# Expert tiles written plainly into a table of two rows per node and merged by pairs, in a graph layer with a mixture of experts

**Profile.** The page is one execution under the profiler, slowest core; times in us unless marked ns, Lnnn a source line. Parts: engine busy times, 40 slices in busy tenths (PEclk is TensorE's granted clock), DMA queues, the critical chain, the costliest instruction groups (busy, mean ns, idle before and its releaser), DMA issues.

```text
span 1393.6 us, 21109 instructions
## 1 busy us (share of the span) xinstructions
PE 1103.1 (79%) x6086; PEld 967.7 (69%) x6087; DVE 802.8 (58%) x2598; ACT 425.1 (31%) x794; POOL 1028.8 (74%) x1040
## 2 busy tenths in 40 slices
PE   0378999999969678778776977877787778788888
PEld 0268888989858567667666866766676667676777
DVE  6956766776756646546546545655565445544334
ACT  5502323233323223323332322323232324122222
POOL 6577777777777777777777777777777767777751
PEclk9889999999989989889888988998999989999999
DMA  9776666667465565655656565655656666687663
GB/s 334 242 232 220 194 183 186 189 211 219 138 179 173 137 183 161 190 147 149 195 148 191 156 185 146 192 149 161 181 151 177 161 169 179 180 203 198 180 163 92
DMA packets 149747, 251.81 MB, mean 181 GB/s; under 512 B 25088, under 2 KB 86784, under 8 KB 149504
## 3 DMA queue, kind: packets, MB, share of 16 engines
q0 software_dynamic: 55536, 126.90, 35.3%
q1 hardware_dynamic: 90832, 120.25, 27.2%
q10 hardware_dynamic: 3264, 3.28, 0.7%
HBM read 212.09 MB, written 38.24 MB: 180 GB/s over the span
## 4 chain that ended last, share of the span: by engine, by line
PE 71%; issue 13%; DVE 11%; POOL 2%; DMA 1%; ACT 1%; DVEq 1%; SPq 0%; POOLq 0%; ACTq 0%
PE bank L828 27%; PE bank L904 15%; PE bank L930 11%; PE bank L938 4%; PE bank L816 4%; PE bank L857 3%; PE bank L859 3%; DVE agg L1177 2%; DVE onehot L1118 2%; POOL ring L584 1%; ACT heap L689 1%; PE bank L954 1%; DMA heap<-in_x 1%; PE bank L965 1%; DVE heap L1294 1%
## 5 line engine op out<-in xcount | busy, mean ns | idle before, releaser
L584 POOL DMA_INDIRECT ring<-feature_table,src_sb x768 | 750.7, 977 | 245.8 <-issue 230.5
L828 PE MATMUL bank<-ring,onehot 128*128 128x257 f32 x1568 | 443.4, 433 | 258.5 <-issue 194.9
L828 PEld LDWEIGHTS bank<-ring,onehot 128*128 128x128 f32 x1568 | 330.9, 216 | 331.8 <-issue 258.3
L1177 DVE SCALAR_TENSOR_TENSOR agg<-bank,in_first,agg 128x257 f32 x196 | 94.6, 483 | 263.1 <-PE bank L828 206.7
L904 PE MATMUL bank<-row_t,heap 128*128 128x128 f32 x1520 | 194.2, 283 | 0.0
L1294 DVE TENSOR_TENSOR heap<-bank,b_sb 128x512 f32<-128x512 f32 x127 | 87.7, 690 | 178.2 <-PE bank L904 134.2
L904 PEld LDWEIGHTS bank<-row_t,heap 128*128 128x128 f32 x1520 | 188.8, 202 | 0.5
L930 PE MATMUL bank<-heap 128*128 x760 | 184.1, 386 | 4.3 <-DVE y_out L1303 2.3
L744 ACT ACTIVATE row_t<-bank,gb_sb 128x128 f32<-128x128 f32 x190 | 76.7, 454 | 332.0 <-PE bank L816 330.0
L751 ACT ACTIVATE heap<-heap 128x512 f32<-128x512 f32 x127 | 80.0, 630 | 299.2 <-DVE heap L1294 299.1
L930 PEld LDWEIGHTS bank<-heap 128*128 128x128 f32 x760 | 140.6, 193 | 21.6 <-issue 5.0
(11 more groups left out here) (162 smaller groups left out, 1216.2 us busy)
## 6 DMA issues: line engine op xcount, KB each, us to landing
heap<-in_w SPq DMA_DIRECT2D x270, 256.0 KB
ring<-feature_table,src_sb POOLq DMA_INDIRECT x768
row<-expert_rows SPq DMA_DIRECT2D x95, 129.0 KB, 4.2
xf<-in_x SPq DMA_DIRECT2D x49, 128.0 KB, 3.5
ff<-feature_table SPq DMA_DIRECT2D x49, 128.0 KB, 4.3
out<-xf SPq DMA_DIRECT2D x45, 128.0 KB, 1.7
feature_table<-heap SPq DMA_DIRECT2D x6, 896.0 KB, 5.8
heap<-in_w SPq DMA_DIRECT2D x4, 1024.0 KB, 5.7
```

What stands on the lines that cost most here:

```text
L584: pool.indirect_dma_start(ring[:, q * GT + i, 0:D], None, x if t < RAW else table, bass.IndirectOffsetOnAxis(src_sb[:, k:k + 1], 0)).then_ ...
L828: last = pe.matmul(bank[t % 2][:, 0:D + 1], onehot[:, q, i, :], ring[:, q * GT + i, :], start=(i == 0), stop=(i == GT - 1))
L1177: last = dve.scalar_tensor_tensor(out=a, in0=bank[t % 2][:, 0:D + 1], scalar=mask[:, g:g + 1], in1=a, op0=ALU.mult, op1=ALU.add)
```

**Old kernel.**

| what | value |
|---|---|
| median of 3 runs | 1391.26 us |
| the profiled execution's own time | 1395.36 us |
| its span | 1393.6 us |
| TensorE matmul busy | 1103.1 us (79%) |
| VectorE busy | 802.8 us (58%) |
| ScalarE busy | 425.1 us (31%) |
| GpSimd busy | 1028.8 us (74%) |
| gathers on GpSimd, 768 | 750.7 us, 977 ns each |
| accumulating tile stores on GpSimd, 95 | 78.7 + 77.3 us, 1.64 us each |
| mean granted clock of TensorE | 0.918 |

**Task.**

```python
def layernorm(x): ...                       # over the 256 features
# graph layer
feat = layernorm(x)
agg  = segment_sum(feat[src], dst)          # 100,000 gathered rows
deg  = segment_sum(1, dst)
x    = x + feat @ W_self + agg / max(deg, 1) @ W_neigh + b
# two of eight experts for each node
xn     = layernorm(x) * gamma + beta
top, i = top_k(xn @ W_r + b_r, 2);  w = softmax(top)
y      = sum over the two: w * (gelu(xn @ W1[e] + b1[e]) @ W2[e] + b2[e])
out    = x + y
```

**Change tried.** Each node has two rows of its own in a new table, `node_rows`, one for each of its two experts. The node number that travels with a row in an expert's list becomes the number of such a row. A tile's weighted rows are written there by a plain indirect transfer, which waits for the last but one. The blocks' own values stay in SBUF, in the places of their sums (`agg`). A merge of a block loads its pairs of rows, adds the two, adds the block's value and stores the sum to the output. 25 blocks are merged in the stage, in slots that follow from a list of claims (by the time that the tiles of list c are written, the blocks up to m are complete), which VectorE verifies in the run; 19 are merged at the end, with GpSimd for the first addition. Full tiles are handed out so that an expert with several fresh ones gives all but one first. Loads of the last block's `W1` move from SyncE's queue to ScalarE's, and padding rows go to 16 tiles of empty rows.

```diff
+MERGE_CLAIMS = ((28, 12), (32, 16), (36, 20), (40, 24), (42, 28), (46, 32))
+MERGE_BUFFERS = 10
+MERGE_BEHIND = 6
...
+    merges = []
+    at = 0
+    for n, upto in (*MERGE_CLAIMS, (NB - 2, NB - 2)):
+        c = [n for n, _ in lists].index(n)
+        at = max(at, tile_at["add"][lists[c][1] - 1] + 4)
+        for m in range(len(merges) and merges[-1][0] + 1, upto + 1):
+            if m not in DENSE_BLOCKS:
+                merges.append((m, c, at if c < len(lists) - 1 and at < NG else None))
+                at += 2
...
# SyncE
-                for n in routed_in(t, "store"):
-                    store_x1(main, n, NB - 1 - n)
+                for i in merges_in(t, -1):
+                    store_merged(i)
+                for i in merges_in(t, 2):
+                    load_pair(i)
...
-            for e in range(NE):
-                load_w1(e)
+            for i in range(STAGE_MERGES, len(merges) + MERGE_BEHIND):
+                if i < len(merges):
+                    load_pair(i)
+                if i >= STAGE_MERGES + MERGE_BEHIND:
+                    store_merged(i - MERGE_BEHIND)
+            def load_pair(i):
+                n, c, at = merges[i]
+                k = merge_buffer[i]
+                if k >= 2:
+                    sp.wait_ge(summed, NG)
+                io, base = merge_io[k]
+                sp.wait_ge(io, base + 32 * merge_use[i])
+                tiles_put(hold, main, lists[c][1])
+                b = NB - 1 - n
+                sp.dma_start(merge_b[k], node_rows[2 * P * b:2 * P * (b + 1), :].rearrange("(p c) d -> p (c d)", c=2)).then_inc(io, 16)
...
# GpSimd
-            def add_rows(S, j):
-                hold(S.y_added, 16 * j)
+            def put_rows(S, j):
+                if S.planned:
+                    tiles_put(hold, S, max(j - 1, 0))
...
                 hold(S.y_set, j + 1)
-                pool.indirect_dma_start(out, bass.IndirectOffsetOnAxis(row[S.slot(j, XR)][:, D + 1:R].bitcast(I32), 0),
-                                        y_out[S.slot(j, XY)][:, :], None, compute_op=ALU.add).then_inc(S.y_added, 16)
+                pool.indirect_dma_start(node_rows, bass.IndirectOffsetOnAxis(row[S.slot(j, XR)][:, D + 1:R].bitcast(I32), 0),
+                                        y_out[S.slot(j, XY)][:, :], None).then_inc(S.y_put[S.slot(j, 2)], 16)
...
+            for i in range(STAGE_MERGES, len(merges)):
+                add_pair(i)
...
# VectorE
+            def add_pair(i):
+                k = merge_buffer[i]
+                io, base = merge_io[k]
+                dve.wait_ge(io, base + 32 * merge_use[i] + 16)
+                dve.tensor_tensor(merge_b[k][:, 0:D], merge_b[k][:, 0:D], merge_b[k][:, D:2 * D], ALU.add).then_inc(halved, 1)
+
+            def add_x1(i):
+                m = merge_b[merge_buffer[i]][:, 0:D]
+                dve.wait_ge(halved, i + 1)
+                dve.tensor_tensor(m, m, x1_of(main, merges[i][0]), ALU.add).then_inc(merged, 1)
...
+                for i in merges_in(t):
+                    add_pair(i)
+                    add_x1(i)
...
                 for e in dense_in(t - 1):
                     dense_sum(e)
+                    for i in merges_beside(e):
+                        add_x1(i)
...
# hand_out, VectorE: the full tiles of an expert but one go first, then the rest
+                after(dve.tensor_scalar(given[:, :], fresh[:, :], -1.0, 0.0, ALU.add, ALU.max))
+                after(dve.tensor_tensor_scan(upto[:, 1:], ones[0:1, 0:NE], given[:, :], 0.0, ALU.mult, ALU.add))
                 after(dve.tensor_scalar(upto[:, 1:], upto[:, 1:], float(k), None, ALU.min))
+                dve.tensor_copy(rest_upto[:, 0:1], upto[:, NE:])
+                after(dve.tensor_tensor(given[:, :], upto[:, 1:], upto[:, 0:NE], ALU.subtract))
+                after(dve.tensor_tensor(fresh[:, :], fresh[:, :], given[:, :], ALU.subtract))
+                after(dve.tensor_tensor_scan(rest_upto[:, 1:], ones[0:1, 0:NE], fresh[:, :], 0.0, ALU.mult, ALU.add))
+                after(dve.tensor_scalar(rest_upto[:, 1:], rest_upto[:, 1:], rest_upto[:, 0:1], float(k), ALU.add, ALU.min))
+                after(dve.tensor_tensor(fresh[:, :], rest_upto[:, 1:], rest_upto[:, 0:NE], ALU.subtract))
+                after(dve.tensor_tensor(given[:, :], given[:, :], fresh[:, :], ALU.add))
+                after(dve.tensor_tensor_scan(upto[:, 1:], ones[0:1, 0:NE], given[:, :], 0.0, ALU.mult, ALU.add))
```

More of the change, by code:

```diff
@@ L22 @@
 XP = 6
-XR = 10
+XR = 9
 XW = 3
 XY = 6
-CONSTS = 18
+CONSTS = 20
+EMPTY = 16
 RAW = 4
@@ L112, in plan @@
     tile_at["add"] = [max(tile_at["add"][:j + 1]) for j in range(len(tight))]
-    return done_at, block_at, dense_at, lists, tile_at, list_of, order
+    merges = []
[7 more added lines that the diff above has]
+                at += 2
+    return done_at, block_at, dense_at, lists, tile_at, list_of, order, merges
 def build(nc, x, src, dst, w_self, w_neigh, b_gnn, gamma, beta, w_r, b_r, w1, b1, w2, b2, out):
@@ L129, in build @@
     assert first_of[-1] == NB and NG % GS == 0 and NJ_ALL <= P and DK == 2 and NE == 8
-    done_at, block_at, dense_at, lists, tile_at, list_of, order = plan(NB, NG, NE)
+    done_at, block_at, dense_at, lists, tile_at, list_of, order, merges = plan(NB, NG, NE)
     NJ = len(list_of)
@@ L133, in build @@
     UNITS = EARLY + NJ
+    merge_buffer = [i % 2 if at is not None else i % MERGE_BUFFERS for i, (n, c, at) in enumerate(merges)]
+    merge_use = [merge_buffer[:i].count(merge_buffer[i]) for i in range(len(merges))]
+    STAGE_MERGES = len([at for n, c, at in merges if at is not None])
     unit_of_tile = [order.index((True, j)) for j in range(NJ)]
@@ L250, in build @@
         upto = sb("upto", [1, NE + 1])
+        given = sb("given", [1, NE])
+        rest_upto = sb("rest_upto", [1, NE + 1])
         handed = sb("handed", [1, NE])
@@ L261, in build @@
         two_shares = sb("two_shares", [P, 2])
-        acc = [dst_i[:, a * D:(a + 1) * D].bitcast(F32) for a in range(2)]
-        dense_t = dst_i[:, 2 * D:2 * D + DK * P].bitcast(F32).rearrange("p (k t) -> p k t", k=DK)
+        dense_t = dst_i[:, 0:DK * P].bitcast(F32).rearrange("p (k t) -> p k t", k=DK)
         assert 2 * D + DK * P <= NT
+        pair = sb("pair", [P, 2 * D])
+        ring_flat = ring[:, :, :].rearrange("p a b -> p (a b)")
+        merge_b = [dst_i[:, DK * P:DK * P + 2 * D].bitcast(F32), pair[:, :]]
+        merge_b += [ring_flat[:, k * 2 * D:(k + 1) * 2 * D] for k in range(MERGE_BUFFERS - 2)]
+        snap = sb("snap", [1, len(MERGE_CLAIMS), NE])
+        late = sb("late", [1, len(MERGE_CLAIMS) + 1])
         row = [sb(f"row{s}", [P, R]) for s in range(XR)]
@@ L366, in build @@
             sem(n) for n in ("d_hidden", "d_biased", "d_gelu", "d_result", "d_sum", "d_share", "d_out"))
+        halved, merged = sem("halved"), sem("merged")
+        merge_io = [(s, 16) for s in x_in] + [(sem(f"merge_io{k}"), 0) for k in range(MERGE_BUFFERS - len(x_in))]
         LAST = NB - 1
@@ L385, in early_in, with merges_in, merges_beside, tiles_put @@
             return [u for u in range(EARLY) if dense_at[step][u] - ahead == t]
-        def stores_of(slot, n):
-            return len([m for m in range(n + 1) if m % XF == slot and m not in DENSE_BLOCKS])
+        def merges_in(t, ahead=0):
+            return [i for i in range(STAGE_MERGES) if merges[i][2] - ahead == t]
+        def merges_beside(e):
+            return range(STAGE_MERGES + 3 * e, min(STAGE_MERGES + 3 * (e + 1), len(merges)))
+        def tiles_put(hold, S, count):
+            if S.planned:
+                for k in range(2):
+                    hold(S.y_put[k], 16 * ((count + 1 - k) // 2))
+            else:
+                hold(S.y_put[0], 16 * count)
+        def x1_of(S, n):
+            return agg[:, NB - 1 - n, 0:D] if S.planned else agg[:, bass.ds(n, 1), 0:D].rearrange("p o d -> p (o d)")
         def dense_in(t):
@@ L429, in load_nodes, with store_merged @@
                 s = S.slot(n, XF)
-                hold(S.normal, S.freed(n, XF))
-                hold(S.x1_out[s], 16 * (stores_of(s, n - 1) if S.planned else n))
+                hold(S.x1_set, S.freed(n, XF))
                 sp.dma_start(xf[s][:, :], nodes(x, b)).then_inc(S.node_in[s], 16)
                 sp.dma_start(ff[s][:, :], nodes(table, b)).then_inc(S.node_in[s], 16)
[L435 to L438, removed]
+            def load_pair(i):
[8 more added lines that the diff above has]
+                sp.dma_start(merge_b[k], node_rows[2 * P * b:2 * P * (b + 1), :].rearrange("(p c) d -> p (c d)", c=2)).then_inc(io, 16)
+            def store_merged(i):
+                k = merge_buffer[i]
+                sp.wait_ge(merged, i + 1)
+                io, _ = merge_io[k]
+                sp.dma_start(nodes(out, NB - 1 - merges[i][0]), merge_b[k][:, 0:D]).then_inc(io, 16)
             def all_placed(S, n):
@@ L452, in close_lists @@
```

(113 more changed lines are left out.)

61 lines of the change are left out of this document (28 added, 33 removed).

**Estimate beforehand.** The prediction took GpSimd, building descriptors of indirect transfers, to bound the long stage. It wrote 1391.3 - 55 + 5 + 4 = 1337, then 1341 us with a little more lost to TensorE's chains; range 1324 to 1364 us.

**Outcome.** The kernel now needs 3.5% less time.

The kernel after the change takes 1345.07 us, the median of 8 runs (1338.61 to 1347.24), against 1393.11 us (1390.86 to 1395.35, 8 runs) for the kernel before. The ratio is 0.9647, with a 95% interval from 0.9626 to 0.9669, so it is 3.5% faster. The profiled execution took 1347.39 us, with a span of 1345.6 us against 1393.6 us.

The account below looks back on a forecast made before the run.

Parts of the forecast that it names:

- GpSimd sets the stage: Long stage, 300 to 1300 us: GpSimd busy 771.4 us, idle nearly all its own issue, waiting only 2.5 us on TensorE.
- The stage loses 55 us: Long stage: 86 plain tile stores each save 0.62 us, 53 us, plus 3.0 us of waits for the previous store.
- 5 us given back for denser slots: Long stage: 5 us added because TensorE now comes last at times in the denser slots.
- 4 us for the merges at the end: Kernel's end: 19 merges charged 4 us, much of their work hidden beside the last dense block.
- The sum: Whole kernel: 1391.3 - 55 + 5 + 4 written as 1337, then 1341 us with a little lost to TensorE's chains.
- The other side, 1405 us: Stage hardly shortens, TensorE's and VectorE's slots matching GpSimd's; end merges stand bare: about 1405 us; chance of slower 0.09.

**Why the prediction was right.**

The main cause of the measured outcome is the price of a tile's store on GpSimd. In the long stage GpSimd has no slack: its indirect transfers and their issue follow each other almost without a pause, and the stage lasts as long as they do. The 95 tile stores cost it 78.7 + 77.3 us when they accumulate and 48.6 + 48.5 us when they overwrite, 1.64 against 1.02 us each. Two runs show this. With nothing changed in the kernel before but the accumulation taken out of these stores, it took 1340.1 us instead of 1394.0. With accumulation put back into the kernel after and all else left, it took 1398.1 us.

- **GpSimd sets the stage.** Forecast from its having almost no waits for TensorE. This was right: the last gather moved from 1335.3 to 1279.3 us, 56.0 us, and the busy time of the stores ahead of it shrank by 54.3. The chain of waits of the kernel before pointed elsewhere (TensorE 71%, GpSimd 2%): the profile puts 194.9 of TensorE's 258.5 idle us before the matmuls on gathered rows down to issue, and the chain seldom passes over to the gathers. The engine's own list of waits was the better witness.
- **The stage loses 55 us.** 86 stores times 0.62 us, which is 53, and 3 us of waits for the store before were forecast; 56.0 us were measured. The stores gave 54.3 us, for there are 87 of them ahead of the last gather: 143.5 us of busy time before and 89.2 us after. The waits did not go. They were 3.3 us and are 3.0, though a store now waits only for the last but one. So the sum came out closer than its terms; the last 2 us are small differences between two executions. The first fence has the stores up to the last gather in the kernel before, the second in the kernel after.

```profile
L606 POOL DMA_INDIRECT out<-inside,row x45 | 74.1, 1646 | 16.8 <-issue 13.5 <-DMA out<-y_out,row 3.0 <-DMA out<-inside,row 0.3
L606 POOL DMA_INDIRECT out<-y_out,row x42 | 69.4, 1652 | 16.1 <-issue 16.1
```

```profile
L673 POOL DMA_INDIRECT node_rows<-inside,row x45 | 45.5, 1012 | 16.1 <-issue 13.1 <-DMA node_rows<-y_out,row 2.7 <-DMA node_rows<-inside,row 0.3
L673 POOL DMA_INDIRECT node_rows<-y_out,row x42 | 43.7, 1040 | 12.8 <-issue 12.5 <-DVE rows L1330 0.3
```

- **5 us given back for denser slots.** Hardly needed. GpSimd's waits for TensorE before its gathers grew from 13.5 to 16.5 us over the whole run, and they were 11.4 us in the run that left out the merges at the end and kept those in the stage, so even these 3 us are not shown to be the change's. VectorE took on 45 us of busy time (802.8 to 847.9 us) without the stage's showing it.
- **4 us for the merges at the end.** This term was too small: the end took 8.0 us more, of which some 6 are the merges'. From the last gather to the end it was 66.3 us, 58.8 without the 19 merges and 58.3 in the kernel before. Another 1.7 us fell to a stretch in which TensorE's granted clock was 0.72; the kernel before with plain stores alone, which has no merges, lost 1.6 us in the same way. The kernel without the merges in the stage, with the same 19 at the end, took 62.7 us, 4.4 more than the kernel before, and lost nothing to the clock there. The forecast took much of the merges' work for hidden beside the last dense block. But their additions stand in VectorE's order between that block's steps, and near its end the next step waits until a merge's pair has landed: the dense block took 32.1 us in place of 29.0. Behind the issue of the last store came 6.4 us in place of 3.2.
- **The sum.** It was added up wrongly: 1391.3 - 55 + 5 + 4 is 1345.3, where the forecast wrote 1337 and then allowed a little more, to 1341. The measured 1345.1 us agrees with the terms as a whole because the 5 us that were hardly needed stood in for the 4 us that the end took beyond its term. That is luck.
- **The other side, 1405 us**, needed TensorE's and VectorE's slots to be as long as GpSimd's. They were not: TensorE rose from 73% to 85% busy in a late window, and GpSimd still hardly waited for it (5.6 us from 300 to 1250 us).

The end of the kernel after can be read in the chain of waits, pieces in order of time (start, us, what held it up):

```profile
1318.55 4.98 DMA out<-ring
...
1323.95 6.25 DMA out<-ring
...
1330.26 3.77 DMA ring<-node_rows
...
1334.10 0.74 POOL ring L680
...
1334.86 0.04 DVE ring L1394
...
1335.20 0.70 DVE heap L1446
...
1335.92 0.64 ACT heap L832
...
1336.60 2.01 PE bank L1049 x8
```

A merge's store must land before its buffer takes the next pair (the two pieces of `out<-ring`), then the pair lands, GpSimd adds it, VectorE adds the block's value, and only behind that in VectorE's order comes the bias of the dense block (L1446), which ScalarE and TensorE wait for. With 19 merges on 10 buffers, that round trip had become the end's chain. In the kernel before, the chain over the eight experts of the last dense block lies almost wholly on TensorE. The round trip is long where the DMA engines are full: from 1318 to 1332 us of the kernel after they were busy throughout and moved 372 GB/s, against 94 GB/s in the same stretch without the end merges. A merge's store took 4.9 us to land there (the median of eight), and 1.8 us at the very end. No run tells the share of the traffic from that of VectorE's order. The two windows (the last two columns are DMA share and GB/s):

```profile
1318.00:1332.00 14.00, 14.00 (x98) 13.17 (x97) 9.83 (x22) 1.89 (x3) 6.33 (x9) 1.00 1.04 372
```

```profile
1311.00:1325.00 14.00, 14.00 (x98) 13.17 (x97) 6.27 (x12) 2.53 (x4) 0.00 (x0) 1.00 0.29 94
```

The Trainium skill, "DMA: Bandwidth & Descriptors", section "SWDGE vs HWDGE vs iDMA", says that accumulation in a transfer is to be had from GpSimd alone, where software works out the descriptors. The trace agrees in that these transfers occupy GpSimd, 1.64 us for each accumulating store of 128 rows of 1 KB and 1.02 us for each plain one.

**What to carry to other kernels.**

Where GpSimd's indirect transfers fill a stage, count what each kind costs that engine, and move the adding to an engine with slack: a plain row store in a place of its own and a later dense add cost GpSimd less than an accumulating store, though more bytes move (265.4 MB in place of 251.8 here). Read whether an engine is the limit from what it waits for, not from its busy share or from the chain of waits. Work that is put off to the end needs its own place there, on the DMA engines too: in an engine's fixed order, a step that waits for a transfer also holds back what stands behind it.

**What the runs showed of the hardware.**

An accumulating indirect store is not just slower on GpSimd, it is more packets for the same bytes. GpSimd's queue in the kernel before, and in the kernel after:

```profile
q0 software_dynamic: 55536, 126.90, 35.3%
```

```profile
q0 software_dynamic: 46416, 126.90, 31.2%
```

The columns are packets, MB, and share of 16 engines' span. The difference is 9,120 packets, which is 96 for each of the 95 stores. The runs bear it out: 55,536 packets with accumulation put back, 46,416 with it taken out of the kernel before.

Short VectorE steps became about four times longer beside GpSimd's additions of pairs at the end. In the timeline of the kernel after, and of the kernel without end merges at the same step:

```profile
1307.67 0.72 DVE L1311 TENSOR_TENSOR lead<-top 128x1 f32<-128x1 f32 x1
...
1308.30 2.77 POOL L680 TENSOR_TENSOR ring<-ring 128x256 f32<-128x256 f32 x4
...
1309.12 0.66 DVE L1314 TENSOR_TENSOR choice<-iota,top_f 128x16 f32<-128x16 f32 x1
1309.81 0.64 DVE L1316 TENSOR_TENSOR both<-choice 128x8 f32<-128x8 f32 x1
```

```profile
1300.99 0.16 DVE L1314 TENSOR_TENSOR lead<-top 128x1 f32<-128x1 f32 x1
...
1301.59 0.18 DVE L1317 TENSOR_TENSOR choice<-iota,top_f 128x16 f32<-128x16 f32 x1
1301.81 0.17 DVE L1319 TENSOR_TENSOR both<-choice 128x8 f32<-128x8 f32 x1
```

These steps lie on the way to the last dense block, whose first bias add came 3.28 us after its first matmul in the kernel after and 2.14 us without end merges, so 1.1 of the 3 us by which the dense block was longer are lost there. The Trainium skill, "SBUF — State Buffer", section "SBUF: two separate sides", says that a VectorE instruction with two SBUF inputs and a GpSimd instruction that reads SBUF shut each other out of a shared pair of ports for a whole instruction. The trace agrees for `choice` and `both`, which ran beside the additions: 0.66 and 0.64 us in place of 0.18 and 0.17, about the 0.7 us of one GpSimd addition. For `lead`, 0.72 us in place of 0.16, the record does not show the overlap: it ends 0.1 us after the first addition's recorded start.
